# A ViT layer with a mixture of experts: attention turned to d by token, logits from raw sums, and a last stage in five groups

### What does this kernel compute?

```python
h = concat([cls, patches @ W.T + b]) + pos            # 16 images x 37 tokens = 592 rows of 256
Q, K, V = rope(h @ Wq.T + bq), rope(h @ Wk.T + bk), h @ Wv.T + bv
a = softmax(causal(Q @ K.T / 16)) @ V @ Wf.T + bf     # within one image
h = layernorm(h + a)
logits = h @ gate                                     # 8 experts
w, chosen = top_k(logits, 2); w = softmax(w)
y = sum_k w_k * (silu(h @ w1[e_k]) * (h @ w3[e_k])) @ w2[e_k]      # inner width 1024
out = layernorm(h + y)
```

### Which lines change?

In the front, attention is computed as d by token, so that the residual is added in that layout (from `hb`, which holds the embedding with its biases). A matmul with `unit` (an identity beside the centred gate) turns the sum to token by d and gives the logits in the same pass. These logits aren't scaled by the reciprocal of the standard deviation; the ranks of one token don't depend on it, and the gap of the two chosen logits is multiplied by it later. The softmax's division is done on ScalarE before the probabilities are transposed. Statistics are read from PSUM. Warm-up matmuls are taken out but for one, the projections are reordered, and the order by load comes after the first expert's rows. The last stage works in five groups of 128 tokens (the last 80); the rows with their weights and places are copied into these groups by ten DMAs.

```diff
+TG = -(-TOK // 128)
+TAIL = [min(128, TOK - g * 128) for g in range(TG)]
...
-SUMS_AHEAD = 3
+SUMS_AHEAD = 2
...
+                if p == SHARES_TURN:
+                    sp.wait_ge(s_last_w, 1)
+                    for g, p0, tg, q0, n in pieces():
+                        sp.dma_start(tok_row[q0:q0 + n, tg, :], h1_row[p0:p0 + n, g, :]).then_inc(s_tok_row, 16)
...
             def attention(g):
...
-                pe.matmul(bank[0:n, ATTN_BANK[g % 2], 0:D], probT[0:n, g % 2, 0:n], v_sb[0:n, g, :],
-                          start=True, stop=True).then_inc(s_attn_mm, 1)
...
+                for m in range(DT):
+                    last = pe.matmul(turned(g)[:, m, :], v_sb[0:n, g, m * 128:(m + 1) * 128], probT[0:n, g % 2, 0:n], start=True, stop=True)
+                last.then_inc(s_attn_mm, 1)
+
+            def pre(g):
+
+                n = GROUP[g]
+                pe.wait_ge(s_preT, g + 1)
                 for k in range(DT):
...
+                    last = pe.matmul(bank[0:n, PRE_BANK[g], k * (GAP + E):(k + 1) * (GAP + E)], preT[:, g % 2, k, 0:n], unit[:, k, :],
+                                     start=True, stop=True)
+                last.then_inc(s_pre_mm, 1)
...
+            pe.wait_ge(s_attn_w, 16)
+            pe.wait_ge(s_hT, 1 + DT)
+            queries_keys(0, 0)
+            pe.wait_ge(s_hT, 1 + 2 * DT)
+            value_projection()
+            queries_keys(0, 1)
+            queries_keys(1, 0)
+            front_sums()
+            pe.wait_ge(s_rope, 2)
+            scores(0)
+            pe.wait_ge(s_bias_col, 1)
+            pe.wait_ge(s_vf_w, 1)
+            queries_keys(1, 1)
...
-            keep_warm(ROUTE_WARM, (2, 3, 4))
             ahead(0)
-            keep_warm(SELECT_WARM, (2, 3, 4))
-
-            first_rows(range(SPLIT))
+            pre(4)
+            pre(5)
+            first_rows((0, 1))
+            ahead(1)
+            first_rows(range(2, NG)).then_inc(s_x0_mm, 1)
             pe.wait_ge(s_place, 1)
-            keep_warm(1, (1,))
-            ahead(1)
-            keep_warm(SELECT_WARM, (2, 3, 4))
-            first_rows(range(*BATCHES[1])).then_inc(s_x0_mm, 1)
+            keep_warm(1, (7,))
             pe.wait_ge(s_count, 1)
-            keep_warm(1, (0,))
...
+            for g in range(4):
+                normalise_pre(g)
+            for g in (4, 5):
+                root(g, s_mv, s_std)
+            for g in (4, 5):
+                normalise_pre(g)
+            act.wait_ge(s_h1, NG)
             load_table(ACT.Silu, 2)
...
+            def turned_in(g):
...
+                dve.tensor_tensor(preT[:, g % 2, :, 0:n], turned(g), hb[:, :, g * GT:g * GT + n], ALU.add).then_inc(s_preT, 1)
+
+            def logits(g):
+
+                n = GROUP[g]
+                dve.wait_ge(s_pre_mm, g + 1)
+                dve.tensor_reduce(logit[0:n, g, :], bank[0:n, PRE_BANK[g], GAP:GAP + 2 * E].rearrange("p (k e) -> p e k", k=DT),
+                                  AX_X, ALU.add).then_inc(s_logit, 1)
+
+            def statistics(g):
+
+                dve.bn_stats(stats[0:GROUP[g], g, :], pre_rows(g)).then_inc(s_link, 1)
+                linked[0] += 1
+                aggregate(g, s_mv)
...
             dve.wait_ge(s_place, 1)
+            logits(3)
             select_first(0)
+            logits(4)
+            statistics(4)
+            one_over_std(3, s_std, s_rstd)
+            logits(5)
+            select_first(1)
             route(1)
+            select_first(2)
+            statistics(5)
+            places(1)
+            one_over_std(4, s_std, s_rstd)
+            dve.wait_ge(s_place, 2)
+            select_first(3, 4)
+            one_over_std(5, s_std, s_rstd)
+            select_first(5)
             row_index(0)
-            places(1)
-            dve.wait_ge(s_place, 2)
-            select_first(1)
-
+            dve.wait_ge(s_x0_mm, 1)
+            dve.tensor_copy(xT[:, 0, 0, :], bank[:, X0_BANK[0], 0:SLOTS]).then_inc(s_x0, 1)
             by_load()
             row_index(1)
-            dve.wait_ge(s_x0_mm, 1)
-            dve.tensor_copy(xT[:, 0, 0, :], bank[:, 5, 0:SLOTS]).then_inc(s_x0, 1)
...
-            dve.wait_ge(s_mix, NG)
-            for g in range(NG):
+            dve.wait_ge(s_mix, TG)
+            for g in range(TG):
                 late_sum(g)
```

More of the change, by code:

```diff
@@ L58 @@
 BY_VECTOR = (NG - 2, NG - 1)
[L59 removed]
+TAIL_BY_VECTOR = (TG - 2, TG - 1)
 WARM = 6
[L61 removed]
+SELECT_WARM = 3
+GAP = 128
+BLOCK = GAP + 2 * E
 C_ID = 0
@@ L82, with pieces @@
 V_W = V_POS + DT * T
+def pieces():
+    for g in range(NG):
+        t = g * GT
+        while t < g * GT + GROUP[g]:
+            end = min((t // 128 + 1) * 128, g * GT + GROUP[g])
+            yield g, t - g * GT, t // 128, t % 128, end - t
+            t = end
 def shape_constants():
@@ L324, in vit_layer @@
         s_selT = sem("s_selT")
-        s_y_tok = [sem(f"s_y_tok{g}") for g in range(NG)]
-        s_late_tok = [sem(f"s_late_tok{g}") for g in range(NG)]
+        s_tok_row = sem("s_tok_row")
+        s_y_tok = [sem(f"s_y_tok{g}") for g in range(TG)]
+        s_late_tok = [sem(f"s_late_tok{g}") for g in range(TG)]
         s_last_w = sem("s_last_w")
@@ L385, in rows_after @@
             return 0 if p == LAST else 1
[L387 to L407, removed]
+        FRONT_BANK, VF_BANK = 3, 2
+        VALUE_BANK = (4, 5, 4, 5, 4, 5)
+        PRE_BANK = (0, 1, 2, 3, 4, 5)
+        PROB_BANK = (7, 6)
+        SCORE_BANK = (7, 2, 3)
+        AHEAD_BANK = (7, 6)
+        X0_BANK = (0, 1)
         LAST_Y_BANK = (4, 5)
@@ L500, in _ @@
                 sp.wait_ge(o_y_dram, 16 * ST * E * PASSES)
-                sp.wait_ge(s_mix, NG)
+                sp.wait_ge(s_mix, TG)
                 token_rows(lambda g: o_y_tok)
[L504 to L508, removed]
+            for g, n in enumerate(TAIL):
+                if g in TAIL_BY_VECTOR:
+                    sp.wait_ge(s_out_late, TAIL_BY_VECTOR.index(g) + 1)
+                else:
+                    sp.wait_ge(s_out, g + 1)
+                sp.dma_start(out_rows[g * 128:g * 128 + n, :], out_sb[0:n, g, :]).then_inc(s_out_dram, 16)
+            sp.wait_ge(s_out_dram, 16 * TG)
             sp.wait_ge(s_zeros, 16 * ZERO_DMAS)
@@ L564, in scatter @@
                                             y_sb[0:h, par, t, :], None).then_inc(s_y_dram[par], 16)
-            for g in range(NG):
-                again(g)
+            shifts((0,), s_rstd, s_shift)
+            again(0)
+            shifts((1,), s_rstd, s_shift)
+            again(1)
+            shifts((2, 3), s_rstd, s_shift)
+            again(2)
+            again(3)
+            shifts((4, 5), s_rstd, s_shift)
+            again(4)
+            again(5)
             pool.wait_ge(s_tags, 2)
@@ L589, in _ @@
                     pool.sem_inc(o_scatters, 1)
-            shifts(range(BY_VECTOR[0]), s_rstd2, s_shift2)
+            for g in range(TAIL_BY_VECTOR[0]):
+                n = TAIL[g]
+                pool.wait_ge(s_rstd2, g + 1)
+                pool.tensor_scalar(shift2[0:n, g:g + 1], mv2[0:n, g, 0:1], rstd2[0:n, g:g + 1], -1.0,
+                                   ALU.mult, ALU.mult).then_inc(s_shift2, 1)
         @block.tensor
@@ L615, in _, with front_sums, queries_keys @@
                 last.then_inc(s_patch_mm, 1)
[L617 to L627, removed]
+            def front_sums():
+                pe.wait_ge(s_gate, 32)
+                pe.wait_ge(s_unit, 1)
+                for k in range(DT):
+                    pe.matmul(bank[:, FRONT_BANK, 0:E], ones_f[:], gate_sb[:, k, :], start=(k == 0), stop=(k == DT - 1))
+                for m in range(DT):
+                    for k in range(DT):
+                        last = pe.matmul(bank[:, FRONT_BANK, E + m:E + m + 1], attn_w_sb[:, 3, k, m * 128:(m + 1) * 128],
+                                         vec[:, V_BV + k:V_BV + k + 1], start=(k == 0), stop=(k == DT - 1))
+                last.then_inc(s_gate_mm, 1)
+            def queries_keys(half, w):
+                for eo in range(2):
+                    for k in range(DT):
+                        last = pe.matmul(bank[:, 4 * (1 - half) + 2 * w + eo, 0:HALF_T],
+                                         attn_w_sb[:, w, k, eo * 128:(eo + 1) * 128],
+                                         hT[:, k, half * HALF_T:(half + 1) * HALF_T], start=(k == 0), stop=(k == DT - 1))
+                last.then_inc(s_qk_mm, 1)
             def cols(g):
@@ L653, in scores @@
                     for eo in range(2):
-                        last = pe.matmul(bank[0:n, SCORE_BANK[j], (g % 2) * 128:(g % 2) * 128 + n], qk[:, 0, eo, cols(g)],
+                        last = pe.matmul(bank[0:n, SCORE_BANK[j], score_cols(g)], qk[:, 0, eo, cols(g)],
                                          qk[:, 1, eo, cols(g)], start=(eo == 0), stop=(eo == 1))
                 last.then_inc(s_score_mm, 1)
[L658 to L683, removed]
             def probs_transposed(g):
                 n = GROUP[g]
```

(177 more changed lines are left out.)

375 lines of the change are left out of this document (177 added, 198 removed).

### Where does the old version spend its time?

How to read it: one execution, slowest core, us unless ns; L and a number is a source line. 1 busy time by engine, 2 the same in 40 slices (tenths; PEclk the granted TensorE clock), 3 DMA queues, 4 the chain that set the end, 5 groups by cost and what they waited for, 6 DMA issues and landing times.

```text
span 185.4 us, 3063 instructions
## 1 busy us (share of the span) xinstructions
PE 174.7 (94%) x1119; PEld 159.1 (86%) x1121; DVE 74.0 (40%) x282; ACT 49.3 (27%) x142; POOL 38.7 (21%) x57
## 2 busy tenths in 40 slices
PE   7799999999999999899999999999999999999950
PEld 3577788848687999799999999999999999999930
DVE  0041785589554223222312502412402302347794
ACT  3000013958201220132033113213213114133273
POOL 6000372015047750040004004003003004003010
PEclk9999999999589999999999999999999999999996
DMA  6999999981004992992794297298198298451404
GB/s 141 323 412 337 381 384 374 384 345 66 0 25 106 417 403 57 340 357 106 256 363 148 58 415 265 42 394 318 38 398 310 50 413 287 121 164 50 125 16 115
DMA packets 14354, 43.16 MB, mean 233 GB/s; under 512 B 1967, under 2 KB 6386, under 8 KB 11138
## 3 DMA queue, kind: packets, MB, share of 16 engines
q1 hardware_dynamic: 13022, 40.40, 60.9%
q0 software_dynamic: 1216, 2.51, 4.1%
q10 hardware_dynamic: 100, 0.05, 0.1%
HBM read 32.59 MB, written 10.36 MB: 232 GB/s over the span
## 4 chain that ended last, share of the span: by engine, by line
PE 86%; DVE 6%; DMA 2%; issue 2%; SPq 1%; ACT 0%; DVEq 0%; POOLq 0%; POOL 0%; ACTq 0%
PE bank L782 40%; PE bank L871 18%; PE bank L613 5%; PE bank L624 4%; PE bank L644 3%; DMA patch_sb<-patches 2%; PE bank L599 2%; PE bank L757 2%; PE bank L702 2%; PE bank L773 2%; PE bank L765 1%; PE bank L654 1%; DVE resid L1395 1%; PE bank L723 1%; DVE v_sb L1461 1%
## 5 line engine op out<-in xcount | busy, mean ns | idle before, releaser
L782 PE MATMUL bank<-xT,w_sb 128*128 128x208 f32 (+6 forms) x512 | 76.0, 307 | 0.9 <-DVE xT L1297 0.8
L782 PEld LDWEIGHTS bank<-xT,w_sb 128*128 128x128 f32 x512 | 73.8, 190 | 1.4 <-DVE xT L1297 0.9
L1406 DVE TENSOR_TENSOR hid<-gated,bank 128x208 f32<-128x208 f32 (+6 forms) x64 | 21.1, 330 | 74.4 <-ACT gated L1038 74.4
L871 PE MATMUL bank<-hid,w_sb 128*128 128x208 f32 (+5 forms) x224 | 34.6, 312 | 0.0
L1038 ACT ACTIVATE gated<-bank 128x208 f32<-128x208 f32 (+6 forms) x64 | 19.9, 311 | 52.4 <-PE bank L782 52.4
L871 PEld LDWEIGHTS bank<-hid,w_sb 128*128 128x128 f32 x224 | 33.2, 190 | 0.1
L563 POOL DMA_INDIRECT home_rows<-y_sb,home_idx x12 | 11.6, 966 | 77.3 <-ACT y_sb L1029 75.5
L613 PE MATMUL bank<-patch_sb,tok_w_sb 128*128 128x288 f32 x48 | 12.7, 423 | 1.2 <-DMA patch_sb<-patches 1.2
L613 PEld LDWEIGHTS bank<-patch_sb,tok_w_sb 128*128 128x128 f32 x48 | 9.5, 201 | 4.6 <-DMA patch_sb<-patches 2.1
L1019 ACT ACTIVATE yT<-bank 128x416 f32<-128x416 f32 (+5 forms) x7 | 3.2, 461 | 33.1 <-PE bank L871 33.1
L599 PE MATMUL bank<-warm_b 128*128 128x512 bf16 x21 | 8.8, 523 | 1.4 <-DVE warm_b L1093 1.2
(11 more groups left out here) (142 smaller groups left out, 163.0 us busy)
## 6 DMA issues: line engine op xcount, KB each, us to landing
w_sb<-w SPq DMA_DIRECT2D x24, 1024.0 KB, 6.9
x_rows<-blank SPq DMA_DIRECT2D x1, 5160.0 KB, 28.5
patch_sb<-patches SPq DMA_DIRECT2D x5, 288.0 KB, 5.2
home_rows<-y_sb SPq DMA_DIRECT2D x4, 320.0 KB, 7.6
patch_sb<-home_rows SPq DMA_DIRECT2D x5, 224.0 KB, 4.0
attn_w_sb<-attn_w SPq DMA_DIRECT2D x1, 1024.0 KB, 8.1
late_rows<-y_sb SPq DMA_DIRECT2D x2, 320.0 KB, 10.5
late_tok<-late_rows SPq DMA_DIRECT2D x5, 112.0 KB, 2.1
```

The lines of the kernel that those rows point to most:

```text
L782: last = pe.matmul(bank[:, m % 4, which * SLOTS:which * SLOTS + width], w13_sb[:, par, which, c0:c0 + 128], x[:, k, 0:width], start=(k == ...
L871: last = pe.matmul(bank[:, 4, m * w:(m + 1) * w], w2_sb[:, par, t, m * 128:(m + 1) * 128], hid[:, t, 0:w], start=(t == 0), stop=(t == MT - 1))
L1406: dve.tensor_tensor(hid[:, m, 0:w], gated[:, m % 2, 0:w], bank[:, m % 4, SLOTS:SLOTS + w], ALU.mult).then_inc(s_hid, 1)
```

### What were the times without the change?

| | |
|---|---|
| time, median of 3 runs | 186.57 us (185.43 to 187.21) |
| the profiled execution | 187.26 us, its span 185.4 us |
| TensorE busy | 174.7 us (94%) |
| VectorE busy | 74.0 us (40%) |
| ScalarE busy | 49.3 us (27%) |
| GpSimd busy | 38.7 us (21%) |
| first matmul of the first expert, from the span's start | 57.89 us |
| granted TensorE clock from 58 to 172 us | 1.00 in every stretch |
| last expert's up projections end (chain of waits) | 171.35 us |

### What did the forecast say?

It took a chain crossing engines to bound the kernel where the change acts, TensorE the experts between. Terms -4.7 - 2.2 + 2.2 + 1.9 - 1.2 = -4.0 us gave 182.6 us, range 179.5 to 185.8.

### What happened to the run time?

New time over old: 1.0221, so slower.

The changed kernel takes 189.69 us (median; 188.88 to 191.06), against 186.0 us for the kernel before, measured with it: 1.0221 times as long, with a 95% interval of 1.0168 to 1.0275. It is slower. The profile shows an execution of 191.06 us, the longest of the four, with a span of 188.8 us against 185.4. Two of the executions profiled further down (192.02 and 193.34 us) were slower ones than their kernels' other executions, so of them only the order of events and the shape of the traffic are read.

The account below looks back on a forecast made before the run.

Parts of the forecast that it names:

- The step that failed: Between front and last stage: experts stay bound by TensorE; ten row copies and GpSimd's dispatch have slack, the latter little.
- a term of 1.9 us for a low clock: First expert's matmuls: without warm-up matmuls, some 3.8 us at 1.2 GHz fall there, costing half, 1.9 us.
- The front's terms: Front, up to the first expert: 4.7 us and 2.2 us earlier, with 2.2 us taken back.
- Routing that was to begin 4.7 us earlier: Front, batch 0: logits from raw sums leave about 1.5 us in place of 6.2 after group 2's attention sum.
- The load order of the experts: Front: it moves behind the copy of the first expert's rows, gaining another 2.2 us.
- What the last group's normalisation and the load of the Silu table were to take back: Before the first expert's first matmul: last group's statistics to normalise end last, Silu table loads behind them; 2.2 us lost.
- The last stage: Last stage: one group fewer saves a step of 0.84 us and about 0.4 us of late sums; 1.2 us.
- The rival in the text: Front: busier VectorE and low-clock TensorE eat 6.9 us, then delay second expert's dispatch: 189 us; slower by over 1%: 0.06.

### Why was the prediction wrong?

Forecast were 182.6 us and, at 0.77, a gain of over 1%; measured were 189.69 us, a loss of 2.2%.

- **The step that failed** was that the experts between front and last stage stay bound by TensorE, because the ten small row copies and the dispatch on GpSimd (its writes of the experts' rows) have slack, "the latter little". Neither had: TensorE waited 3.9 us for rows behind the copies and 2.8 us for rows behind the dispatch, and the loss behind the copies alone undid the gain: with half of GpSimd's writes left out, which removed the other, the kernel still took 185.76 us.
- **The main cause of the slowdown is the ten row copies on SyncE's DMA queue.** Issued by GpSimd, at nearly the same time and with the same bytes, they turn 189.69 us into 183.43 us, 1.3% below the kernel before. With neither the copies nor the five groups (new front, old last stage) the kernel took 185.23 us, 0.5% below it.
- **They cost in two ways.** They hold the queue: SyncE's sequencer issues them from 136.2 to 146.4 us, 0.6 to 1.9 us each, where a weight load takes mostly 0.33 to 0.38; the last expert's loads, which stand behind them and could have begun when TensorE had done the sixth expert's up projections at 144.7, begin at 147.7. And they leave a backlog: the last expert's rows then take 12.7 us to land, where they took 7.4 before. Measured from when TensorE is ready for them (159.23 before, 157.54 after), the rows are issued 2.8 us later and take 5.3 us longer; less the 4.3 us by which they used to be early (issued 147.57 + 7.4 against 159.23), that gives 3.8 us; the trace shows TensorE idle for 3.9.
- **The backlog is one of few DMA engines.** With the next weight load held back until the rows had landed, nothing else was left to load, and still the DMA share stood at 0.04 to 0.06 for four microseconds before that, about one engine in sixteen. With each copy cut into a multiple of 16 rows and a rest, there was no such tail and the rows landed in 8.7 us, but twenty issues held the queue longer, and the kernel took 190.0 us. The Trainium skill, in "DMA: Bandwidth & Descriptors", section "Why a DMA increments its semaphore by 16 and not by 1", gives the rule: a copy issued by SyncE runs on the largest number of engines up to 16 that divides its rows, the lowest-numbered ones. By it, the copies of 37, 43 and 17 rows each run on a single engine, 94 and 34 rows on two, 111 and 51 on three, and all share the first. The traces agree (one engine in sixteen; gone with multiples of 16). They don't show which engine it was, nor how much of the shorter landing came of the 5.6 us more that the cut copies had to drain. As an estimate by that rule of the Trainium skill, the first engine carries 243 of the 592 rows, and 42 when they are cut; 243 rows of 1052 bytes at the 25 to 27 GB/s of the tail are some 10 us of work.
- **Each wait cost a second time.** TensorE's clock was at 1.2 GHz in its first matmuls behind both waits: 5.91 us in place of 3.08 and 6.21 in place of 4.12, 4.9 us beside the 6.8 us of the waits. With warm-up matmuls in the two waits these took 3.08 and 4.19 us, and the kernel 186.44 us. 5.91 is the highest of six traces: behind a first wait of 2.6 to 3.2 us in the five others, the same 16 records took 4.50 to 5.15 us. The prediction had a term of 1.9 us for a low clock, but put it on the first expert, whose 64 records took 11.52 us before and after. A low clock in the front did come in two of the eight traces with the new front, and the first expert then began some 3 us later; in the changed kernel's own trace it didn't.
- **The dispatch was the second loss.** Before the change the second expert's rows already came just in time: TensorE waited 0.18 us for them. GpSimd's twelve writes to the experts' row tables take 14.7 us from the first's start to the last's end (49.75 to 64.48); they began 3.5 us earlier (the last copy of the normalised rows ends at 48.8, and the first write follows at 49.75), while TensorE came 7.64 us earlier. Of the front's gain, 2.97 us went into the wait and 2.98 us into the clock behind it. With half of the writes left out, both were gone in the trace, and the kernel took 185.76 us with the copies' loss still in it.
- **The front's terms** had the right sign, but the gain was undersized and the part taken back oversized. Routing that was to begin 4.7 us earlier, by a chain of 1.5 us in place of 6.2, began 6.2 us earlier, partly by luck: from group 2's attention sum to the last logits it took 2.1 us (36.39 to 38.50), not 1.5, but that sum itself came 2.1 us earlier (38.50 to 36.39), which had no term. The load order of the experts moved out of the way as foreseen, 2.2 us. What the last group's normalisation and the load of the Silu table were to take back, 2.2 us, was 0.8 (6.20 + 2.24 - 7.64); the table was loaded from 48.38 to 49.66 us, while TensorE still gathered the rows. The first expert began 7.64 us earlier.
- **The last stage** was right: 1.2 us forecast for five groups in place of six, and from the last expert's first matmul to the end of the span the trace gives 4.64 - 3.4 = 1.2 us. The medians give 1.8 (185.23 with six groups, 183.43 with five and the copies on GpSimd's queue).
- **The rival in the text**, 189 us by a busier VectorE and a low clock in the front that eat its gain and then delay the dispatch, had the right time by luck. In the changed kernel's trace VectorE didn't eat the gain and the clock stayed at 1.00 there; the delayed dispatch was real, but the larger part came from SyncE's queue, which it didn't name.

The sum by the traces, as differences of the table's times: -7.64 (front) + 2.97 + 2.98 (first wait, its clock) + 4.22 + 2.11 (late wait, its clock) - 1.24 (last stage) = +3.4 us.

Not tried: the copies on SyncE's queue spread over several turns, or the cut copies on GpSimd's queue. So it isn't known how much of the loss is the queue's holding and how much the backlog, other than by the 2.8 and 5.3 us above.

### What carries over to other kernels?

A DMA added to a queue is costed twice: by the time that its issue holds what stands behind it, and by the backlog that it leaves for what is loaded next; ten copies of 17 to 111 rows, 0.6 MB in all, cost 6.3 us here on one queue against another. When a front is made faster, ask for each engine that feeds the next stage whether it has moved as far; the stage begins with the slowest, and here a wait of 0.18 us became one of 2.84 us. An idle stretch of TensorE of about 3 us is to be counted with its low clock behind it (here another 1.4 to 2.8 us behind waits of 2.6 to 3.2 us), or filled with warm-up matmuls.

### What did the runs show of the hardware that was not expected?

- Issue time on SyncE's queue differs by transfer, and not by size: mostly 0.33 to 0.38 us for a weight load of 1 MB, 0.62 to 1.93 us for a row copy of 17 to 114 KB, and among these 0.63 us for 94 rows but 1.73 us for 34. GpSimd issued the same ten copies in 5.28 us, SyncE in 10.16 us.
- The issuing engine matters beyond issue time. The last expert's rows landed 9.3 us after their issue with the copies on GpSimd's queue, 12.7 us with them on SyncE's, and 7.1 us without copies. The Trainium skill, in "DMA: Bandwidth & Descriptors", section "Issuing engines are not separate DMA queues", says that issuing from other engines only saves the sequencer's time. Here the measurement decides: it also changed when other loads landed.
- A 37-row copy took 9.29 us to land behind its nine neighbours.
- The clock was 1.00 from 41 to 58 us in the changed kernel's trace, with one warm-up matmul there, and 0.81 and 0.79 in the kernel before, with over ten. It isn't the same in every execution: two of the eight traces with the new front had 0.71 and 0.72 from 41 to 49. Between the experts it fell behind waits of 2.6 us and more, and not when these were filled.
